# A routing table filled one layer earlier, a new order of work in the pair attention, and one vector pass less for the keys of the linear attention

### What is the reference?

```python
def _L1_ffn_ref(x, W_fc, ln_w, ln_b, W_proj):           # ternary layer
    h = gelu(einsum('btd,hd->bth', x, absmean(W_fc)))   # weights become -1, 0, 1
    h = layernorm(h, ln_w, ln_b)
    return einsum('bth,dh->btd', h, absmean(W_proj))

def _L2_xattn_ref(x, y, y_mask, W, b):                  # pair attention
    x_proj = relu(x @ W.T + b); y_proj = relu(y @ W.T + b)
    scores = where(y_mask, -inf, x_proj @ y_proj.T)
    return softmax(scores) @ y

def _moe_forward(x, gate_w, gate_b, w1, b1, w2, b2, ln_g, ln_b):   # layer 2, 8 experts, top 2
    logits = (x @ gate_w + gate_b) / 0.9
    keep = the two largest logits of each token
    expert_out = gelu(x @ w1[e] + b1[e]) @ w2[e] + b2[e]
    out = sum over e of softmax(masked logits)[e] * expert_out[e]
    return layernorm(out) * ln_g + ln_b

def _L3_xattn_ref(x, context, Wq, Wkv, null_kv, ...):   # linear attention, 8 heads of 64
    k = concatenate([nk, k], axis=2)     # one null key ahead of the 64 keys
    v = concatenate([nv, v], axis=2)
    q = softmax(layer_norm(x @ Wq), axis=-1) * 8
    k = softmax(k, axis=2)               # over the 65 keys
    ctx = einsum('bhnd,bhne->bhde', k, v)
    out = einsum('bhnd,bhde->bhne', q, ctx)
    return layer_norm(out) @ Wout

x = x + tanh(g) * block(layernorm(x))    # for each of the eight blocks
```

### What does the change do?

It has three parts. First, the whole input table of layer 2 (35,072 rows of 528 bytes, 18.5 MB) is filled with empty rows during the ternary layer, in 35 DMAs that start when that layer's weights have been asked for; the layer ends only when they have landed. The nine fills of the tails and the waits for them go away. Second, in the pair attention TensorE does the projection of the context and the router's positions at the end of a step, in front of the logits, where they stood behind the scores; and VectorE does the residual of a step ahead of the slots of the step three before, where it did it behind. Third, in the linear attention the limit by the null key and the addition to the keys become one VectorE instruction; ScalarE gets a small extra instruction per tile, a Relu over 128x8 that gives the null key's exponent its argument.

```diff
@@ class Router
-            pool.memset(self.fill[:, :, 0:D], 0.0).then_inc(s["filled"], 1)
-            pool.memset(self.fill[:, :, D:ROW], NOWHERE).then_inc(s["filled"], 1)
...
         dve.wait_ge(s["total_ps"], 1)
-        V.tensor_copy(r.tail[:, :], ps[0:1, 0:E]).then_inc(s["tail_ready"], 1)
...
-    def fill_tails(self, sp):
-        sp.dma_start(r.rows_in[E * self.stride:E * self.stride + CHUNK, :]..., self.fill[:, :, :]).then_inc(s["tails_filled"], 16)
-        sp.wait_ge(s["tail_ready"], 1)
-        for e in range(E):
-            at = sp.value_load(r.tail[0:1, e:e + 1], min_val=e * self.stride, max_val=e * self.stride + T)
-            sp.dma_start(r.rows_in[bass.ds(at, CHUNK), :]..., self.fill[:, :, :]).then_inc(s["tails_filled"], 16)
-    def tails_filled(self, sp):
-        sp.wait_ge(self.s["tails_filled"], 16 * (self.r.experts + 1))
@@ def ternary_ffn(..., table):
+        empty = ph.sb("empty", [P, FILL, ROW])
...
             sp.dma_start(lnb[:, :], ln_b).then_inc(s["w_in"], 16)
+            sp.wait_ge(s["empty_ready"], 2)
+            count, step = 0, P * FILL
+            for first in range(0, table.shape[0], step):
+                n = min(step, table.shape[0] - first)
+                sp.dma_start(table[first:first + n, :].rearrange("(p a) d -> p a d", p=P), empty[:, 0:n // P, :]).then_inc(s["table_filled"], 16)
+                count += 1
+            sp.wait_ge(s["table_filled"], 16 * count)
...
+            pool.memset(empty[:, :, 0:D], 0.0).then_inc(s["empty_ready"], 1)
+            pool.memset(empty[:, :, D:ROW], NOWHERE).then_inc(s["empty_ready"], 1)
@@ def pair_programs, tensor
             scores(i + 1)
-            project_context(i + 3)
-            router.positions(pe, i - 3, ps_l[:, 256:512])
             turn_p(i)
             turn_x(i + 2)
             values(i)
             project(i + 2)
+            project_context(i + 3)
+            router.positions(pe, i - 3, ps_l[:, 256:512])
             router.logits(pe, i - 2, ps_l)
             router.turn(pe, i - 1, ps_r)
@@ def pair_programs, vector
+            residual(i)
             router.slots(dve, i - 3, ps_l[:, 256:512])
-            residual(i)
             router.statistics(dve, i, s["summed"])
@@ def pair_programs, rows_sent and done
         router.scattered(sp)
-        router.tails_filled(sp)
@@ def linear_programs, scalar
+            act.wait_ge(s["above_ready"], t + 1)
             reused(act, s["nvt_ready"], t)
-            nc.scalar.activation(ek[:, I:I + H], nmk[:, :], ACT.Exp, bias=nk[:, :]).then_inc(s["ek_ready"], 1)
+            nc.scalar.activation(ek[:, I:I + H], above[:, :], ACT.Exp, scale=-1.0).then_inc(s["ek_ready"], 1)
+        def null_exponents(t):
+            act.wait_ge(s["mk_ready"], t + 1)
+            reused(act, s["ek_ready"], 2 * t)
+            nc.scalar.activation(above[:, :], nmk0[:, t % 2, :], ACT.Relu, bias=nnk[:, :], scale=-1.0).then_inc(s["above_ready"], 1)
...
             turned_outputs(i - 1)
+            null_exponents(k)
             key_exponents(k)
@@ def linear_programs, vector, key_centred
-            V.tensor_scalar(nmk[:, :], nmk0[:, :], nnk[:, :], None, ALU.min).then_inc(s["mk_steps"], 1)
-            dve.wait_ge(s["mk_steps"], 2 * t + 2)
-            V.tensor_tensor(kc[:, :].rearrange("p (c k) -> p c k", k=S), ps_kv[:, :].rearrange("p (c k) -> p c k", k=S),
-                            nmk[:, :].unsqueeze(2).broadcast_to([P, H, S]), ALU.add).then_inc(s["kc_ready"], 1)
+            V.scalar_tensor_tensor(out=kc[:, :].rearrange("p (c k) -> p c k", k=S), in0=nmk0[:, t % 2, :].unsqueeze(2).broadcast_to([P, H, S]),
+                                   scalar=nnk[:, :], in1=ps_kv[:, :].rearrange("p (c k) -> p c k", k=S), op0=ALU.min, op1=ALU.add
+                                   ).then_inc(s["kc_ready"], 1)
```

More of the change, by code:

```diff
@@ L22 @@
 UNROLL = 8
+FILL = 8
 CHUNK = 256
@@ L728, in __init__ @@
         self.chunk_base = ph.sb("chunk_base", [1, MAX_SLOTS // CHUNK], I32)
-        self.tail = ph.sb("tail", [1, experts], I32)
 class Router:
@@ L767, in __init__ @@
             self.more, self.line = sb("more", [P, E, NC]), sb("line", [P, NC])
-            self.fill = sb("fill", [P, CHUNK // P, ROW])
         names = ("wg_in consts step rows_ready turned_ps turned_ready lg_ps lg_read member_ready running_ready pos_ps pos_read "
                  "slots_ready scattered stats_ready gap_ready exp_ready weighed").split()
-        names += "total_ps tail_ready filled tails_filled allotted".split() if cap is None else []
+        names += "total_ps filled allotted".split() if cap is None else []
         names += "aggregated root_ready pool_step".split() if cap is not None or top == 1 else []
@@ L813, in prepare @@
         if self.cap is None:
-            pool.memset(self.fill[:, :, 0:D], 0.0).then_inc(s["filled"], 1)
-            pool.memset(self.fill[:, :, D:ROW], NOWHERE).then_inc(s["filled"], 1)
-            pool.wait_ge(s["filled"], 3)
+            pool.wait_ge(s["filled"], 1)
             pool.tensor_copy(self.starts[:, :], self.starts_i[:, :]).then_inc(s["filled"], 1)
@@ L1090, in allot @@
         dve.wait_ge(s["total_ps"], 1)
-        dve.wait_ge(s["filled"], 4)
-        V.tensor_copy(r.tail[:, :], ps[0:1, 0:E]).then_inc(s["tail_ready"], 1)
+        dve.wait_ge(s["filled"], 2)
         self._step(dve, V.tensor_tensor(self.counted[:, :], ps[:, 0:E], self.base[:, :], ALU.subtract))
@@ L1112, in allot @@
         V.tensor_copy(r.chunk_base[:, :], self.line[0:1, :]).then_inc(s["allotted"], 1)
-    def fill_tails(self, sp):
[L1115 to L1118, removed]
-        sp.wait_ge(s["tail_ready"], 1)
-        for e in range(E):
-            at = sp.value_load(r.tail[0:1, e:e + 1], min_val=e * self.stride, max_val=e * self.stride + T)
-            sp.dma_start(r.rows_in[bass.ds(at, CHUNK), :].rearrange("(p a) d -> p a d", p=P), self.fill[:, :, :]).then_inc(s["tails_filled"], 16)
-    def tails_filled(self, sp):
-        sp.wait_ge(self.s["tails_filled"], 16 * (self.r.experts + 1))
     def exponents(self, act, temp):
@@ L1586, in x_eps_of, with ternary_ffn @@
                                   ).then_inc(self.s["eps_ready"], 1)
-def ternary_ffn(nc, core, name, gate, wfcT_dram, wprojT_dram, ln_w, ln_b):
+def ternary_ffn(nc, core, name, gate, wfcT_dram, wprojT_dram, ln_w, ln_b, table):
     F = wfcT_dram.shape[1]
@@ L1624, in ternary_ffn @@
         s = {n: ph.sem(n) for n in ("w_in filled summed0 sums_ps signs quantised shift_ps shift_ready gated col_ps folded x_shifted xn_ready xnT_ps xnT_ready h_ps "
-                                    "h_ready bn_ready mv_ready ve_ready rs_ready hT_ps hT_ready y_ps x_ready summed").split()}
+                                    "h_ready bn_ready mv_ready ve_ready rs_ready hT_ps hT_ready y_ps x_ready summed empty_ready table_filled").split()}
         root_on_vector, nmr_ready = statistics(nc, ph, core)
@@ L1855, in sync @@
         router.load(sp)
-        router.fill_tails(sp)
     def gpsimd(pool):
@@ L2073, in done @@
         router.scattered(eng)
-        router.tails_filled(eng)
     return Programs(sync, tensor, scalar, vector, gpsimd), rows_sent, psum_free, done, router.s["allotted"]
@@ L2117, in linear_programs @@
     pq = ph.sb("pq", [P, I])
-    nmk0 = ph.sb("nmk0", [P, H])
-    nmk = ph.sb("nmk", [P, H])
+    nmk0 = ph.sb("nmk0", [P, 2, H])
+    above = ph.sb("above", [P, H])
     kc = ph.sb("kc", [P, I])
@@ L2143, in linear_programs @@
         "x_shifted xnT_ps xnT_ready q_ps m_ps qsq_ready ve_ready roots_ready qb_ready mq_ready qc_ready pq_ready qT_ps qT_ready "
-        "k_ps mk_steps kc_ready ek_ready kS_ps kS_ready v_ps v_ready nvt_ready cm_ps cmb_ready rk_ready cms_ready "
+        "k_ps mk_ready above_ready kc_ready ek_ready kS_ps kS_ready v_ps v_ready nvt_ready cm_ps cmb_ready rk_ready cms_ready "
         "o_ps rq_ready o1_ready mo_steps vo_ready oT_ps oT_ready y_ps x_ready summed").split()}
@@ L2483, in key_exponents @@
             nc.scalar.activation(ek[:, 0:I], kc[:, :], ACT.Exp).then_inc(s["ek_ready"], 1)
+            act.wait_ge(s["above_ready"], t + 1)
             reused(act, s["nvt_ready"], t)
-            nc.scalar.activation(ek[:, I:I + H], nmk[:, :], ACT.Exp, bias=nk[:, :]).then_inc(s["ek_ready"], 1)
+            nc.scalar.activation(ek[:, I:I + H], above[:, :], ACT.Exp, scale=-1.0).then_inc(s["ek_ready"], 1)
+        def null_exponents(t):
+            if not is_tile(t):
+                return
+            act.wait_ge(s["mk_ready"], t + 1)
+            reused(act, s["ek_ready"], 2 * t)
+            nc.scalar.activation(above[:, :], nmk0[:, t % 2, :], ACT.Relu, bias=nnk[:, :], scale=-1.0).then_inc(s["above_ready"], 1)
         def output_variance(t):
@@ L2548, in key_maximum @@
             dve.wait_ge(s["k_ps"], t + 1)
-            V.tensor_reduce(nmk0[:, :], ps_kv[:, :].rearrange("p (c k) -> p c k", k=S), AX.X, ALU.max, negate=True).then_inc(s["mk_steps"], 1)
+            reused(dve, s["above_ready"], t - 1)
```

(13 more changed lines are left out.)

### Where does the old version spend its time?

The page is one execution under the profiler, slowest core; times in us unless marked ns, Lnnn a source line. Parts: engine busy times, 40 slices in busy tenths (PEclk is TensorE's granted clock), DMA queues, the critical chain, the costliest instruction groups (busy, mean ns, idle before and its releaser), DMA issues. The chain is left out here.

```text
span 1600.1 us, 36139 instructions
## 1 busy us (share of the span) xinstructions
PE 1224.1 (77%) x11766; PEld 988.5 (62%) x11766; DVE 959.1 (60%) x2776; ACT 731.2 (46%) x1775; POOL 855.0 (53%) x1119
## 2 busy tenths in 40 slices
PE   2888883872888869776349995798888947999991
PEld 1666663761766647454349994566666636888881
DVE  3888782217899867568712223698888832444444
ACT  2766561331788735355114444576555521222222
POOL 1356656343677523536745555578888763333334
PEclk9999885895999989787569998899999967999996
DMA  5222200744333100201267885000001001222216
GB/s 140 96 96 91 79 24 22 202 119 129 105 108 107 42 14 1 75 1 50 74 176 221 225 226 146 1 3 9 15 19 55 19 31 53 74 62 65 78 36 163
DMA packets 153116, 130.04 MB, mean 81 GB/s; under 512 B 21482, under 2 KB 129788, under 8 KB 152960
## 3 DMA queue, kind: packets, MB, share of 16 engines
q1 hardware_dynamic: 130816, 101.57, 22.3%
q0 software_dynamic: 11264, 21.07, 3.9%
q10 hardware_dynamic: 10880, 5.41, 1.4%
HBM read 89.77 MB, written 40.57 MB: 81 GB/s over the span
## 5 line engine op out<-in xcount | busy, mean ns | idle before, releaser
L1371 POOL DMA_INDIRECT l_rows_out<-l3e_y,l3e_target x80 | 77.7, 971 | 166.7 <-DVE l3e_y L1359 149.6
L1321 ACT ACTIVATE l3e_sT<-l3e_ps_h 128x256 f32<-128x256 f32 x160 | 61.3, 383 | 187.9 <-PE l3e_ps_h L1292 151.9
L1345 DVE TENSOR_TENSOR l3e_hT<-l3e_sT,l3e_ps_h 128x256 f32<-128x256 f32 x160 | 67.4, 421 | 99.3 <-ACT l3e_sT L1321 99.3
L1371 POOL DMA_INDIRECT l_rows_out<-l2e_y,l2e_target x80 | 77.8, 972 | 83.5 <-DVE l2e_y L1357 67.1
L1318 ACT ACTIVATE l2e_hT<-l2e_ps_h,l2e_b 128x256 f32<-128x256 f32 x160 | 69.9, 473 | 113.1 <-PE l2e_ps_h L1287 111.1
L1291 PE MATMUL l3e_ps_h<-l3e_xT,l3e_w 128*128 128x256 f32 x320 | 100.9, 397 | 5.1 <-DVE l3e_hT L1345 0.9
L1292 PE MATMUL l3e_ps_h<-l3e_xT,l3e_w 128*128 128x256 f32 x320 | 96.3, 383 | 0.0
L1066 POOL DMA_INDIRECT l_rows_in<-l2a_rt_rows,l2f_slot x64 | 67.1, 1048 | 51.9 <-DVE l2f_slot L1056 34.3
L1301 PE MATMUL l2e_ps_y<-l2e_w,l2e_hT 128*128 128x128 f32 x640 | 79.3, 278 | 0.6 <-ACT l2e_hT L1318 0.3
L1287 PE MATMUL l2e_ps_h<-l2e_xT,l2e_w 128*128 128x256 f32 x320 | 77.5, 386 | 0.6 <-DVE l2e_xT L1336 0.6
L1301 PE MATMUL l3e_ps_y<-l3e_w,l3e_hT 128*128 128x128 f32 x640 | 78.0, 275 | 0.0
(11 more groups left out here) (526 smaller groups left out, 3733.7 us busy)
## 6 DMA issues: line engine op xcount, KB each, us to landing
l2e_w<-in_L_ffn_w SPq DMA_DIRECT2D x80, 256.0 KB
l1a_side<-in_fside_Bx16xSxS SPq DMA_DIRECT2D x32, 512.0 KB, 3.6
l0e_w<-in_L_ffn_w SPq DMA_DIRECT2D x32, 256.0 KB, 3.2
l_rows_in<-l0a_fill_rows SPq DMA_DIRECT2D x14, 528.0 KB, 2.7
l_rows_out<-l0a_fill_rows SPq DMA_DIRECT2D x12, 512.0 KB, 3.5
l3e_w<-in_L_ffn_W SPq DMA_DIRECT2D x24, 256.0 KB
l2e_rows<-l_rows_in ACTq DMA_DIRECT2D x40, 132.0 KB
l3e_rows<-l_rows_in SPq DMA_DIRECT2D x40, 132.0 KB, 2.2
```

What stands on the lines that cost most here:

```text
L1321: nc.scalar.activation(sT[:, f % 2, :], ps_h[f % 2][:, 0:CHUNK], act_func).then_inc(sems["s_ready"], 1)
L1345: nc.vector.tensor_tensor(hT[:, b, f, :], sT[:, f % 2, :], ps_h[2 + f % 2][:, 0:CHUNK], ALU.mult).then_inc(sems["h_ready"], 1)
L1371: pool.indirect_dma_start(out=r.rows_out, out_offset=bass.IndirectOffsetOnAxis(ap=target[:, c % 2, a:a + 1], axis=0), in_=y[:, c % 2, a, : ...
```

### How fast was the old version?

| | before |
|---|---|
| median of 3 runs | 1609.32 us (1600.3 to 1613.57) |
| the profiled execution's own time | 1602.24 us |
| its span in the trace | 1600.1 us |
| PE busy | 1224.1 us (77%) |
| VectorE (DVE) busy | 959.1 us (60%) |
| GpSimd (POOL) busy | 855.0 us (53%) |
| ScalarE (ACT) busy | 731.2 us (46%) |

### Did it help?

The edit saved 1.4% of the run time.

The changed kernel takes 1582.14 us (median, 1578.96 to 1589.76) against 1605.23 us for the kernel before, measured beside it. The ratio is 0.9858, with a 95% interval of 0.9829 to 0.9888: 18 to 27 us faster, 23 in the middle. The forecast was 16 us, to 1592.

What follows compares the result with a forecast made beforehand. It took engines to bound the ternary layer, GpSimd's scatters the pair attention's end, and three nearly full engines the linear attention. 7 + 10 - 1 = 16 us gave 1609 to 1592 us, range 1577 to 1606.

Steps and rivals of the forecast that it cites:

- The fill was free: Ternary layer: 18.5 MB lands in some 51 us, inside its 98; counted as nothing, perhaps 1 us for slowed loads.
- The pair attention was undersized: Pair attention: most of VectorE's wait ahead of the residual goes; of 11 us, 7 were counted as gain.
- GpSimd's backlog of scatters: Pair attention: back-to-back scatters from 777.4, one every 1.27 us, set the end; an earlier start would bring it forward.
- the term for the start: Pair attention: earlier backlog start, sized from VectorE's 11.0 us idle ahead of the residual; 7 us counted.
- the prediction's own steps: Pair attention: most of the 11.0 us wait goes, but early steps' slots come 2.6 us later behind the residual.
- The 2.6 us themselves: Pair attention: slots of early steps come 2.6 us later because VectorE does them behind the residual.
- the backlog from 777.4 on: Pair attention: 27 or so scatters run back to back from 777.4 until 812, one every 1.27 us.
- this stall stays: Pair attention: the 5.16 us stall at 798 was expected to remain after the change.
- the late tails: Pair attention: the tails landed before the last scatter, so their going was worth nothing by itself.
- The reason given: Pair attention: the 5.16 us stall at 798 stays because the experts' weights load then anyway.
- The linear attention came out as forecast: Linear attention: the limit costs 22 us over 32 tiles; less than half comes through, 10 us.

### Why was the prediction right in its direction and its range, and too small in one term?

**The main cause.** The kernel became 23 us faster because TensorE no longer does two things ahead of the pair attention's products, the projection of the context and the router's positions (13 us of the stage by the traces, 12 with TensorE's order alone), and because the keys of the linear attention take one VectorE instruction less per tile (10 us). Alone, the pair attention's new order made the kernel 1.0% faster (interval 0.5 to 1.5), the single key pass 0.6% (0.3 to 0.8); the fill of the table, alone, 0.3% (0.0 to 0.5).

**The fill was free, as forecast.** The prediction worked out some 360 GB/s from the DMA share of another stage, 51 us for 18.5 MB. The trace has 376 GB/s, and the fill ended 50 us ahead of the layer's end. The Trainium skill, DMA: Bandwidth & Descriptors, section Specifications, gives an HBM limit of about 358 GB/s per core; the trace lies a little above it. The ternary layer was 2.6 us longer in the profile of the changed kernel, but the fill is not the cause: with the fill alone the layer took 98.2 us, and two kernels without the fill (TensorE's order alone, and the context's projection moved alone) took 101.1.
**The pair attention was undersized: 7 forecast, 13 measured.** The forecast was that GpSimd's backlog of scatters would begin earlier once TensorE no longer stood waiting for the router's positions ahead of the values. In the steady steps that is what happened. TensorE took its work in the program's order, and with the positions in front it idled until VectorE's picks of the step were counted, while the products that VectorE needed next lay behind that wait. In the kernel before, from the first scatter on, it idled 20.1 us ahead of the positions (us in total, times, longest; the trace names no releaser, in the program it is VectorE's picks):

```profile
PE l2a_ps_l L1031 <- issue: 20.1, 7, 5.5
```

Moving the positions alone took the wait ahead of the residual away in the steps, and the scatters took 88.3 us from first to last instead of 93.0.

The step that failed is the term for the start. The prediction sized its gain from the 11.0 us ahead of the residual; it counted neither VectorE's wait for the scores, 13.7 us ahead of the first scatter, nor the move of the projection of the context, which it does not mention. That projection serves the scores of a later step, and while the pipeline fills it stood in front of the turn and the projection that the next scores wait for. By the stage the positions alone were worth 3.8 us, the projection of the context alone 6.4, both together 12.1. The forecast 7 us is about what the rest of the order added to the move of the projection, from 155.5 us of the stage to 148.5 in the changed kernel and to 147.1 with the order alone; the move left out is what was missing. VectorE's waits ahead of the first scatter (us in total, times, longest), from the lists of the kernel before and after:

```profile
DVE l2a_s L2017 <- PE l2a_ps_s L1909: 13.7, 3, 6.7
DVE x L2033 <- PE l2a_ps_o L1929: 5.5, 3, 2.7
```

```profile
DVE l2a_s L2009 <- PE l2a_ps_s L1901: 7.3, 3, 3.5
DVE x L2025 <- PE l2a_ps_o L1921: 1.6, 2, 1.0
```

The wait for the scores fell by 6.4 us, and the first scatter came 5.7 us earlier, where the prediction's own steps (at most 5.5 us less wait ahead of the residual, but slots 2.6 us later behind it) leave about 3. With the projection of the context moved alone, this wait was 8.2 us and the stage 6.4 us shorter; with the positions moved alone, it stayed at 13.6. The 2.6 us themselves were right: the first scatter came 52.9 us behind the ternary layer with the whole order and 50.3 with TensorE's part of it alone.

Two slips of the prediction changed nothing: the backlog from 777.4 on held 24 scatters, not 27, since the long one fills the time of about three more, and 1609 less 16 is 1593, not 1592.

TensorE's clock is part of this start. The stretches are the first 7 us from the first projection on and the 13 us behind them, in the kernel before and after (length, busy PE, weight loads, DVE, ACT, POOL, granted clock, DMA share, GB/s):

```profile
665.80:672.80 7.00, 5.48 (x9) 2.34 (x10) 4.82 (x3) 1.27 (x2) 7.00 (x8) 0.50 0.97 274
672.80:685.80 13.00, 10.63 (x27) 5.81 (x26) 1.69 (x3) 4.66 (x13) 12.87 (x27) 0.50 0.14 38
```

```profile
665.10:672.10 7.00, 6.33 (x10) 2.83 (x11) 4.79 (x4) 1.96 (x3) 7.00 (x8) 0.50 0.92 262
672.10:685.10 13.00, 10.93 (x62) 7.60 (x61) 6.87 (x23) 8.88 (x26) 12.93 (x26) 0.96 0.13 35
```

Before, TensorE ran both stretches at 1.2 GHz; after, it was busy 6.33 instead of 5.48 of the first 7 us, and the second stretch ran almost all at 2.4 GHz and held 62 matmuls instead of 27. The same second stretch has 0.95 to 0.97 in the three other kernels with the projection of the context moved, and 0.50 in the one with the positions alone moved. The Trainium skill, TensorE: Matmul & The Clock Gate, part 1, says that the default state is throttled and activity releases the throttle; the trace agrees. How the 6 us divide between the shorter queue of work and the faster clock was not measured apart: the first scores start 7.2 us behind the first projection instead of 9.5, all of that still at 1.2 GHz, so about 2 us are the order alone.

**Why the end did not come forward further.** From the fourth step on GpSimd scatters without a pause, 1.27 us each, so its 64 scatters are now the bound of the stage: 85.9 us from the first to the last, of which 80 (63 x 1.27) are the scatters. One of them still takes 4.3 us. The forecast that this stall stays was right: with the late tails gone and nothing else changed it is 5.16 us, as before, so the tails did not cause it. The reason given, that the experts' weights load at that time, fits poorly: the first of these loads is issued 1.5 us after the stall begins in the kernel before (799.90) and 1.2 us ahead of it in the changed one (782.06). What the traces show beside it is a long VectorE instruction, here in the kernel before and after:

```profile
798.25 4.43 DVE L1504 TENSOR_TENSOR x<-x,l2c_lnp 128x4096 f32<-128x4096 f32 x1
798.37 5.16 POOL L1066 DMA_INDIRECT l_rows_in<-l2a_rt_rows,l2f_slot  x1 [0.30 <-issue]
```

```profile
782.31 4.43 DVE L1487 TENSOR_TENSOR x<-x,l2c_lnp 128x4096 f32<-128x4096 f32 x1
783.29 4.29 POOL L1063 DMA_INDIRECT l_rows_in<-l2a_rt_rows,l2f_slot  x1 [0.30 <-issue]
```

In all eight traces the scatter that starts during this instruction ends 0.8 to 0.9 us behind its end, and it is the shorter (4.3 instead of 5.2 us) where it started later in it. No run moved the instruction, so that it causes the stall is likely and not shown.

**The linear attention came out as forecast: 10 us.** The instruction that is gone cost 0.69 us a tile, 22 us in all, for 128x8 elements. The trace of the kernel before shows how its durations spread, and one of them beside a GpSimd instruction:

```profile
L2556 DVE TENSOR_SCALAR l3a_nmk<-l3a_nmk,l3a_nnk x32: 212/643/2412, 1006.5 to 1272.2; 128x8 f32<-128x8 f32 x32
...
1165.52 1.21 DVE L2556 TENSOR_SCALAR l3a_nmk<-l3a_nmk,l3a_nnk 128x8 f32<-128x8 f32 x1
1165.65 1.04 POOL L2213 TENSOR_TENSOR l3a_cms<-l3a_cmb,l3a_rk 128x520 f32<-128x520 f32 x1
```

The same 128x8 instruction takes 212 to 2412 ns (minimum, median, maximum are the three numbers), and the one shown ends at 1166.73 with GpSimd's 128x520 at 1166.69. The one pass reads the keys from PSUM and takes 727 to 748 ns throughout. The Trainium skill, GPSIMD Engine Reference, section Specifications, says that GpSimd's interfaces to SBUF are shared with VectorE, with contention for VectorE instructions in a two-port mode; these rows agree with that, but no row tells whether this instruction ran in such a mode and no run took GpSimd away, so the sharing is not proved as the cause of the spread. Of the 22 us about half came through, 10 us in the changed kernel and 12.6 us in the stage with the key pass alone: behind the saving VectorE waits longer for TensorE, over the 32 tiles 27.7 instead of 24.9 us for the keys and 18.1 instead of 11.4 us for the residual's product. This is the prediction's reason, that with three engines near their limit less than half would come through.

**What stays open.** The parts alone (order, fill, keys) add up to 29 us by their medians, the whole gave 23; with intervals of 4 to 8 us either way on each part this is no contradiction, and no run looked for an interplay. VectorE's new order (the residual ahead of the slots) gave nothing that can be told apart: with TensorE's order alone the kernel was 1.1% faster (0.6 to 1.6).

### What carries over to other kernels?

On an engine that takes its work in the program's order, as TensorE did here, put last in each step what waits for a slow feedback loop (here the router's positions) and what serves a later step (here the projection of the context). Read the waits of a pipeline's start as well as those of its steady steps: an order that costs nothing in the steady state can hold up the filling, and here that was half of the stage's gain. On a VectorE that works beside a busy GpSimd, judge a tiny instruction by the spread of its own durations, not by its size.

### What did the runs show of the hardware?

And filling 18.5 MB beside a running layer, at 376 GB/s in the changed kernel, cost that layer nothing that its length shows: 98.2 us with the fill alone, 98.4 without.
